# GpSimd's weight splitting held back until the gates are known, and every second block of a layer norm normalised by ScalarE

## What was changed

GpSimd splits the first expert at once; before the second it now waits, in ffn0a and ffn1a, until VectorE has normalised everything; before the third it waits, in all four expert layers, for the gates. VectorE makes one more small tensor, NM = -mean * RS, and normalises only the even blocks. ScalarE normalises the odd blocks as RS * X + NM, one group ahead of its copies. TensorE waits for both before it transposes a group.

```diff
--- before.py
+++ after.py
@@ -107,6 +107,7 @@
         SD = sb("SD", [P, NB])
         RS = sb("RS", [P, NB])
         NT = sb("NT", [P, NB])
+        NM = sb("NM", [P, NB])
         LG = sb("LG", [P, NB, E + NL])
         LP = sb("LP", [P, NB, NL + 1])
         EW = sb("EW", [P, NB, NL])
@@ -166,6 +167,7 @@
         STAGE = {L: i + 1 for i, L in enumerate(LAYERS)}
         s_var = sem("variances")
         s_sd = sem("square_roots")
+        s_rs, s_xa = sem("reciprocal_roots"), sem("odd_blocks")
 
         s_lg = sem("router_logits")
         s_lang, s_langd = sem("language_logits"), sem("language_exps")
@@ -290,6 +292,7 @@
                         pe.wait_ge(q["xn"], g + 1)
                         if g >= 2:
                             pe.wait_ge(q["xt"], g - 1)
+                        pe.wait_ge(s_xa, STAGE[L] * NQ - NQ + g + 1)
                         for b in range(BPT):
                             ins = pe.transpose(PS[:, g % 2, b * P:(b + 1) * P], XN[:, g * BPT + b, :], IDN[:, :])
                         ins.then_inc(q["xtps"], 1)
@@ -685,7 +688,17 @@
                 q = s[L]
                 act.wait_ge(s_var, STAGE[L])
                 nc.scalar.activation(SD[:, :], VE[:, :], ACT.Sqrt).then_inc(s_sd, 1)
+                act.wait_ge(s_rs, STAGE[L])
+
+                def odd_blocks(g):
+                    for b in range(g * BPT + 1, (g + 1) * BPT, 2):
+                        ins = nc.scalar.activation(XN[:, b, :], X[:, b, :], ACT.Identity, scale=RS[:, b:b + 1], bias=NM[:, b:b + 1])
+                    ins.then_inc(s_xa, 1)
+
+                odd_blocks(0)
                 for g in range(NQ):
+                    if g + 1 < NQ:
+                        odd_blocks(g + 1)
                     act.wait_ge(q["xtps"], g + 1)
                     if L in FFN:
                         nc.scalar.copy(XS[:, 0, g * QT:(g + 1) * QT], PS[:, g % 2, :])
@@ -830,8 +843,10 @@
                 link(v.tensor_tensor(NT[:, :], NT[:, :], VE[:, :], ALU.mult))
                 link(v.tensor_scalar(NT[:, :], NT[:, :], -0.5, 1.5, ALU.mult, ALU.add))
                 link(v.tensor_tensor(RS[:, :], RS[:, :], NT[:, :], ALU.mult))
+                v.scalar_tensor_tensor(out=NM[:, :], in0=MV[:, :, 0], scalar=-1.0, in1=RS[:, :], op0=ALU.mult,
+                                       op1=ALU.mult).then_inc(s_rs, 1)
                 for g in range(NQ):
-                    for b in range(g * BPT, (g + 1) * BPT):
+                    for b in range(g * BPT, (g + 1) * BPT, 2):
                         ins = v.tensor_scalar(XN[:, b, :], X[:, b, :], MV[:, b, 0:1], RS[:, b:b + 1], ALU.subtract, ALU.mult)
                     ins.then_inc(q["xn"], 1)
 
@@ -1162,6 +1177,10 @@
                 for e in range(E):
                     if L == "ffn0a" and e % 2 == 0:
                         pool.wait_ge(s_w0[e // 2], 4 * DMA)
+                    if e == 1 and L in ("ffn0a", "ffn1a"):
+                        pool.wait_ge(q["xn"], NQ)
+                    if e == 2:
+                        pool.wait_ge(s_gate, NF[L] + 1)
                     for w in range(2):
                         src, hi, lo = raws[w][:, e], parts[0][w][:, e], parts[1][w][:, e]
                         pool.tensor_copy(hi, src).then_inc(s_wlink, 1)
```

## What the kernel has to compute

```python
def _layernorm(x, axis=-1, eps=1e-05):
    m = jnp.mean(x, axis=axis, keepdims=True)
    v = jnp.var(x, axis=axis, keepdims=True)
    return (x - m) / jnp.sqrt(v + eps)
...
x = x + 0.5 * _L0_ffn_ref(_layernorm(x), ...)   # 8 experts 128->512->128, gelu, top 2
x = x + _L0_attn_ref(_layernorm(x), ...)        # 16 heads of 8, causal, l2-normalised q and k
x = x + 0.5 * _L0_ffn_ref(_layernorm(x), ...)
x = x + 0.5 * _L1_ffn_ref(_layernorm(x), ...)   # 8 experts 128->2*256->128, silu(gate)*up, top 2
x = x + _L1_attn_ref(_layernorm(x), ...)        # 16 heads of 8, not causal
x = x + 0.5 * _L1_ffn_ref(_layernorm(x), ...)
```

## Baseline

| what | us |
|---|---|
| time, median of 3 runs | 2002.53 (2002.39 to 2003.96) |
| time of the profiled execution | 1990.53 |
| its span | 1988.7 |
| busy: PE, VectorE, ScalarE, GpSimd | 1812.9, 1477.4, 1337.9, 114.7 |
| 16 normalisations (L835) in ffn0a, attn0, ffn0b | 15.19, 4.19, 15.18 |
| the same in ffn1a, attn1, ffn1b | 12.18, 4.19, 10.79 |
| GpSimd's cast and subtraction of a 128x512 weight (L1167, L1170), mean | 0.61, 1.26 |

### Its profile

The page is one execution under the profiler, slowest core; times in us unless marked ns, Lnnn a source line. Parts: engine busy times, 40 slices in busy tenths (PEclk is TensorE's granted clock), DMA queues, the critical chain, the costliest instruction groups (busy, mean ns, idle before and its releaser), DMA issues.

```text
span 1988.7 us, 35715 instructions
## 1 busy us (share of the span) xinstructions
PE 1812.9 (91%) x12048; PEld 1046.0 (53%) x12048; DVE 1477.4 (74%) x2654; ACT 1337.9 (67%) x1780; POOL 114.7 (6%) x143
## 2 busy tenths in 40 slices
PE   3899979999996899979996999999999999996998
PEld 2677743333333677757773544444444444434776
DVE  6988863200004888888888899999999999927887
ACT  1777736888985577745542487877788787883554
POOL 6000000000005100040000000000000000005000
PEclk9999987999998799979997599999999999997999
DMA  5000000000000200000000000000000000000000
GB/s 140 1 1 0 0 11 1 1 1 1 1 1 1 64 1 0 0 0 1 0 0 0 1 2 2 2 3 2 2 2 2 2 2 2 2 2 1 6 5 11
DMA packets 20471, 13.90 MB, mean 7 GB/s; under 512 B 6464, under 2 KB 17440, under 8 KB 20352
## 3 DMA queue, kind: packets, MB, share of 16 engines
q1 hardware_dynamic: 20352, 12.22, 2.2%
HBM read 10.90 MB, written 1.31 MB: 6 GB/s over the span
## 4 chain that ended last, share of the span: by engine, by line
PE 56%; DVE 24%; issue 14%; ACT 4%; DVEq 1%; SPq 0%; DMA 0%; ACTq 0%
PE PS L332 16%; DVE PM L1052 15%; PE PS L350 13%; PE PS L498 7%; PE PS L485 6%; DVE XN L835 3%; PE PS L583 2%; PE PS L507 2%; PE PS L399 1%; PE PS L489 1%; PE PS L339 1%; ACT SCR L785 1%; ACT SCR L776 1%; PE PS L421 1%; PE PS L310 1%
## 5 line engine op out<-in xcount | busy, mean ns | idle before, releaser
L1052 DVE TENSOR_REDUCE PM<-PS 128x1 f32<-128x512 f32 x1024 | 620.0, 681 | 15.7 <-PE PS L583 10.6
L785 ACT ACTIVATE SCR<-PS 128x1024 f32<-128x1024 f32 x512 | 522.8, 1024 | 139.6 <-PE PS L485 139.2
L332 PE MATMUL PS<-XS,WS 128*128 (+1 forms) x1536 | 398.9, 407 | 12.9 <-ACT XN L725 10.3
L485 PE MATMUL PS<-STK,STK 32*128 32x512 f32 (+1 forms) x1664 | 393.5, 485 | 6.5 <-ACT SCR L776 3.5
L583 PE MATMUL PS<-STK,STK 32*128 32x512 f32 x1024 | 382.8, 515 | 9.1 <-DVE PM L1052 3.9
L711 ACT CAST HS<-XN 128x512 fp32r<-128x512 f32 x384 | 235.9, 618 | 181.3 <-DVE XN L910 181.3
L332 PEld LDWEIGHTS PS<-XS,WS 128*128 128x128 f32 x1536 | 297.8, 196 | 90.0 <-issue 17.6
L507 PE MATMUL PS<-SCR,VA 128*32 128x256 f32 (+1 forms) x4096 | 327.0, 391 | 12.5 <-DVE OS L1004 9.7
L485 PEld LDWEIGHTS PS<-STK,STK 32*128 32x128 f32 x1664 | 154.3, 183 | 323.4 <-issue 193.7
L776 ACT ACTIVATE SCR<-PS 128x1024 f32<-128x1024 f32 (+3 forms) x320 | 261.6, 936 | 46.9 <-PE PS L489 39.0
L350 PE MATMUL PS<-HS,WS 128*128 128x512 f32 x1152 | 283.0, 390 | 7.4 <-DVE HS L914 7.4
(11 more groups left out here) (132 smaller groups left out, 1024.5 us busy)
## 6 DMA issues: line engine op xcount, KB each, us to landing
W<-in_L_ffn_w SPq DMA_DIRECT2D x16, 256.0 KB, 5.6
W<-in_L_ffn_W SPq DMA_DIRECT2D x8, 256.0 KB, 3.9
W<-in_L_ffn_W SPq DMA_DIRECT2D x8, 128.0 KB, 4.0
out<-X SPq DMA_DIRECT2D x4, 256.0 KB, 2.3
WA<-in_wa SPq DMA_DIRECT2D x2, 256.0 KB, 3.4
XN<-in_headspread SPq DMA_DIRECT2D x1, 512.0 KB, 3.4
STK<-max_rows SPq DMA_DIRECT2D x32, 8.0 KB
CON<-in_sel SPq DMA_DIRECT2D x1, 384.0 KB, 5.8
```

The source lines that it names most:

```text
L332: ins = pe.matmul(PS[:, 4 + c, :], wa[x][:, e, c * P:(c + 1) * P], XS[:, y, bass.ds(g * QT, QT)], start=(i == 0), stop=(i == 2))
L485: ins = pe.matmul(PS[:, bank + i, 0:width], STK[1][rows(j), hg, kb * P:(kb + 1) * P], STK[0][rows(j), hg, q0:q0 + width], start=True, stop ...
L785: nc.scalar.activation(prob[:, k % 2, 2 * part:2 * part + 2, :], PS[:, 2 * part:2 * part + 2, :], ACT.Exp, scale=SCALE1).then_inc(q["ex"], 1)
L1052: v.tensor_reduce(PM[:, (k % HG) * BPT + quarter, i:i + 1], PS[:, 5 + turn[1] % 3, :], AX_X, ALU.max).then_inc(q["mused"], 1)
```

## On the chip

Change in run time: -1.3%.

The kernel takes 1977.68 us (median of 4, 1966.52 to 1979.93) against 2002.46 us before (2001.27 to 2003.96): 0.9865 of the time before, 95% interval 0.9827 to 0.9902, so 24.8 us faster. The profiled execution took 1977.43 us, its span is 1975.6 us.

What follows compares the result with a forecast made beforehand. VectorE was taken to bound the expert layers' serial chain before the loop, slowed by GpSimd. Gross 53.3 - 8.4 - 10 + 6 + 4 = 45 us, less 11 us in the loops: net about 34 us, 1968 us, range 1955 to 1983.

Steps and rivals of the forecast that it cites:

- Main cause: Expert layers, before the gates: normalising beside GpSimd's splitting, 53.3 us in four layers, becomes about 8.4 us with GpSimd silent.
- the tail behind the normalisations: Expert layers, up to the router: transposes, copies and logits no longer hide behind the norms, costing 2.5 us a layer, 10 us.
- The first term: Four expert layers: the 53.3 us of normalising become about 8.4 us.
- the halving of VectorE's normalising: Expert layers' chain: VectorE's normalising halves to about 2.1 us a layer, ScalarE doing the rest beside it.
- The smaller gains: Chain before the gates: short reciprocal-root operations get free, about 6 us, and the first layer's router gains 4 us.
- The reciprocal root: Expert layers: its short operations get free of GpSimd, about 6 us in all less 0.2 us a layer for the bias operation.
- the first layer's router: First expert layer: 12.0 us beside GpSimd becomes like the third's 7.9 us, a gain of 4 us.
- What the splitting costs in the loop: Expert loops: VectorE's and GpSimd's subtractions stretch each other; 3 to 4 us per 128-to-512 layer, 2 us per other, 11 us.
- No expert arrived late: Expert loops: GpSimd needs 3.8 us an expert and PE over 5, so no expert arrives late.
- The feared other side: Expert loops: about 70 VectorE subtractions held back some 0.7 us each eat all 45 us, 2008 us; chance of slower 0.03.
- The attention layers gave nothing: Two attention layers: normalisations already at 4.19 us, paced by PE and projections, so no gain.

## Review

### Why the prediction was right on the side and 10 us too hopeful

**Main cause, as forecast.** Before the change, VectorE's layer norm in the expert layers ran beside GpSimd's weight splitting, and only about two normalisations fitted in each 1.9 us of GpSimd. That took 15.2, 15.2, 12.2 and 10.8 us for sixteen, against 4.19 us in the attention layers, where GpSimd is silent. The gates wait for them. Holding GpSimd back until the gates, with VectorE normalising everything, alone took the kernel from 2004.1 to 1978.4 us (its four executions from 1968.9 to 1987.5), and its chains from variances to gates from 121.0 to 85.6 us, the same as the 85.8 us of the whole change. The Trainium skill (SBUF — State Buffer, "SBUF: two separate sides") describes an exclusive lock on ports that VectorE and GpSimd share, held for the whole instruction, the loser waiting. The traces agree: a normalisation took 0.95 us beside GpSimd in place of 0.26, and after the change 37 of the loop's subtractions, which have two SBUF inputs, took 1.09 us beside it in place of 0.69, while 56 of VectorE's products with a PSUM operand took 675 ns beside it, no more than the 683 ns of the others.

**The step that failed: the tail behind the normalisations.** The prediction let 53.3 us of normalising shrink to 8.4 us and charged 2.5 us a layer, 10 us in all, for transposes, copies and logits that no longer hide behind it. The first term held (53.3 to 8.5 us). The tail, from the end of the normalisations to the router, grew from 18.5 to 39.1 us in the four layers, by 20.7 us: this term was half of what it measured, and the prediction had no row for it. At the 0.50 clock of this stretch TensorE's transposes of a group take 1.09 us and its router logits 1.72 us, and a group follows the one before it after 2.45 us. So 11.9 us from the first normalisation to the router is TensorE's pace. Two runs bear this out: with sixteen normalisations on VectorE in 4.19 us it was 11.97 us, and with eight beside GpSimd in 7.24 us it was 12.78 us.

**In the chain, ScalarE's half was given worth it does not have.** The prediction booked the halving of VectorE's normalising as part of the gain. Without that half, the chains take 85.6 us in place of 85.8. ScalarE's 48 normalisations keep it busy for 20.5 us (490 ns each in the profile). It is the other half's substitute: alone, with GpSimd as early as before, it gives 1974.7 us. That version leaves the loops alone (718.5 us) but has longer chains (105.1 us).

**Both halves together probably beat either alone, but why is not shown.** The medians, 1978.4 us with GpSimd held back alone, 1974.7 us with ScalarE's half alone and 1977.7 us with both, mix executions of two lengths (below), in shares that differ by chance or for an unknown reason. In the traces, chains and loops together take 822.3, 823.6 and 818.1 us, against 843.8 before: alone the halves give 21.5 and 20.2 us, both give 25.7. The timed executions agree once those of like clock are compared: with a mean granted clock of 0.943 to 0.945 they took 1968.9 and 1970.8, 1971.7 to 1974.9, and 1966.5 us; with 0.935 to 0.940, 1986.1 and 1987.5, 1983.9, and 1977.4 to 1979.9 us. Both together are shorter each time. Against GpSimd held back alone the traces put the difference in the loops (736.7 against 732.3 us), where the code is the same.

**The smaller gains held.** The reciprocal root, free of GpSimd, gave 6.9 us with the new bias operation included (5.2 us forecast, though its sum kept the 6 us without the deduction), and the first layer's router went from 12.66 to 8.52 us (4 us forecast). Gross this makes 44.8 - 20.7 + 6.9 + 4.1 = 35.1 us, where 45 us had been forecast.

**What the splitting costs in the loop held.** The prediction charged 11 us for GpSimd's splitting meeting VectorE's subtractions in the expert loops. The loops grew by 9.4 us. With zeros written in place of GpSimd's subtractions for experts 2 to 7, and nothing else changed, they were back at 722.3 us from 732.3 (722.9 before). The same section of the Trainium skill says that an operation of VectorE with two SBUF inputs meets the lock only where GpSimd's operation reads SBUF. That run agrees as far as it goes: a fill of 128x512 took 525 to 531 ns whether or not a subtraction of VectorE's ran beside it. It does not show fills alone, since the casts between them read SBUF, and the 24 subtractions of VectorE's beside casts and fills took 0.85 us in the mean. No expert arrived late, as forecast: TensorE never waited for GpSimd in the trace of after, and each of the six was ready about 10 us or more before its first use. The six late experts took GpSimd 5.0 us each in the 128-to-512 layers and 3.7 in the others, the loops 6.5 and 4.9 us an expert; the forecast had put TensorE's share at over 5 in all. The forecast counted 3 to 4 us in each larger layer and 2 us in each smaller; it was 2.6, 2.7, 2.0 and 2.0 us. Two traces without splitting in the loops differ by 4.3 us there, so the 9.4 us is good to no better than that.

**Net.** 35.2 - 9.4 = 25.7 us from the two traces, 24.8 us in the timed runs, against 34 us forecast. The 1977.7 us lie inside the range of 1955 to 1983. The feared other side, all of the gain eaten in the loops, did not come: GpSimd was done 22 to 30 us after the gates, and in place of about 70 subtractions held back by 0.7 us each, 37 in the loop were held back by 0.4 us each in the mean.

**The attention layers gave nothing, as forecast, but one of them differs between the traces.** From its variances to the next layer's, attn0 took 371.5 us before and 381.2 after. The windows of attn0 (length, then PE, PEld, DVE, ACT and POOL busy, granted clock, DMA share, GB/s) show why. TensorE's granted clock sits at 0.50 for longer in the trace of after:

```profile
300.00:320.00 20.00, 17.81 (x72) 6.30 (x72) 7.01 (x9) 12.38 (x20) 0.00 (x0) 0.68 0.00 1
320.00:340.00 20.00, 20.00 (x112) 7.04 (x104) 4.98 (x9) 11.48 (x13) 0.00 (x0) 0.64 0.00 1
340.00:360.00 20.00, 19.75 (x159) 7.72 (x162) 8.20 (x13) 17.95 (x21) 0.00 (x0) 1.00 0.00 1
```
```profile
290.00:310.00 20.00, 17.57 (x77) 6.18 (x76) 6.79 (x9) 12.78 (x20) 0.00 (x0) 0.71 0.00 1
310.00:330.00 20.00, 20.00 (x94) 7.01 (x94) 4.82 (x8) 10.34 (x12) 0.00 (x0) 0.50 0.00 0
330.00:350.00 20.00, 20.00 (x95) 6.63 (x98) 5.02 (x7) 9.44 (x13) 0.00 (x0) 0.50 0.00 1
350.00:370.00 20.00, 20.00 (x144) 7.88 (x136) 5.63 (x9) 14.30 (x18) 0.00 (x0) 0.92 0.00 1
```

The first fence is the kernel before, the second after. TensorE is busy all the time in the windows at 0.50. This does not come from attn0's own code: the kernel with ScalarE's half alone has the same attn0 as after the change and took 371.6 us there, the kernel with zeros has it too and took 383.6 us. The timed executions say that it does not come from the kernel either. One and the same kernel falls into two groups: before, 1990.5 us at a mean granted clock of 0.942 in the profiled execution, and 2002.7 to 2005.1 us at 0.934 to 0.937 in seven timed ones; after, 1966.5 us at 0.945, and 1977.4 to 1979.9 us at 0.938 to 0.940. So the two spans can't be subtracted from each other, but like can be compared with like: 1990.5 - 1966.5 = 24.0 us, which agrees with the 24.8 us of the medians. That attn0 makes the whole step in the timed executions, most of which have no trace, is not shown; with GpSimd held back alone the groups lie 17 us apart. Whether the change alters how often each comes is open: the longer one came in all seven timed executions before and in three of four after, too few to tell. Doubling the router products, to show TensorE's pace directly, was not tried.

### What to carry to other kernels

When two engines get in each other's way in a serial chain, move one of them out of the chain and look first at what stands behind the relieved engine; here VectorE then waited 7.2 to 7.9 us for TensorE at half clock in the third layer, so a second relief of the same engine was worth nothing in the chain. Test the parts of a change alone before adding them up, as two cures for one bottleneck do not add: in the traces they gave 21.5 and 20.2 us alone and 25.7 together. Look at the single executions before trusting a median of four. Work that is moved still meets somebody: it cost 9.4 us in the loops, about a quarter of the 35.2 us that the chain gained.

### What the runs showed of the hardware that was not expected

The costs of the meeting are uneven. A one-input normalisation of VectorE went from 0.26 to 0.95 us beside GpSimd's casts and subtractions, while a two-input subtraction of 128x512 went from 0.69 us to between 0.68 and 1.78 us in the loop (37 of them, mean 1.09), and GpSimd's subtraction there went from 1.26 us to up to 1.81 us: both sides wait. The timeline of after, in ffn0b's loop:

```profile
667.14 0.68 DVE L929 TENSOR_TENSOR HS<-XN,HS 128x512 fp32r<-128x512 f32 x1
667.17 1.79 POOL L1189 TENSOR_TENSOR WS<-W,WS 128x512 fp32r<-128x512 f32 x1
...
675.02 2.38 DVE L929 TENSOR_TENSOR HS<-XN,HS 128x512 fp32r<-128x512 f32 x2
675.05 1.80 POOL L1189 TENSOR_TENSOR WS<-W,WS 128x512 fp32r<-128x512 f32 x1
```

In the first pair GpSimd's subtraction starts 0.03 us after VectorE's and takes 1.79 us, about 0.5 us over its 1.26. In the second, VectorE's two take 2.38 us in place of 1.4, and GpSimd's is longer as well.

The second is attn0's clock: with TensorE busy 20.00 of 20.00 us, its granted clock stayed at 0.50 (1.2 GHz) for two such windows in one execution and rose within such a window in another, and attn0 was 10 us longer in the first. What decides it stays open.
